# A two-layer graph kernel: one block for all four stages, and the root of layer 1's edges moved from GpSimd to VectorE

## The chip, the cores and the metric

The kernel runs on one core of one Trainium2 chip. The metric is the device time of one execution in microseconds, the median over several executions. A profile of one execution stands beside it.

## What is computed

Two message-passing layers over the same 25,000 edges (sorted by their target) and 100,000 nodes of 160 features (64 scalars and 32 vectors of three components). Each layer makes a message for every edge, adds the messages at the edge's target, and normalises x plus the layer's result over the features:

```python
x = _layernorm(x + _L0_gnn_ref(x, node_vec1, edge_attr_4, edge_attr_8, ..., src, dst), axis=-1)
x = _layernorm(x + _L1_gnn_ref(x, node_vec1, src, dst, edge_attr_4, edge_attr_64, ...), axis=-1)
...
def _layernorm(x, axis=-1, eps=1e-05):
    m = jnp.mean(x, axis=axis, keepdims=True)
    v = jnp.var(x, axis=axis, keepdims=True)
    return (x - m) / jnp.sqrt(v + eps)
```

Layer 1's messages need the normalised result of layer 0 at each edge's source, so the reciprocal root of variance plus eps stands once for every edge of layer 1.

## The kernel before

The 25,000 edges are 196 tiles of 128, worked as 98 pairs of tiles; the nodes are 196 groups of 512 rows. There are four stages, and each is an object with one program for each engine (`Engines`):

- `prepare` turns the indices, finds equal targets (`same`), loads and scales the weights, clears `agg0` and gathers `a_src`, the node attribute of each edge's source.
- `edges0` makes layer 0's messages pair by pair. GpSimd (POOL) gathers the sources' rows of x and adds each pair's totals into `agg0` by an indirect DMA (line 597); SP stores the rows for the nodes of the sources in `ybase` and clears `agg1`.
- `edges1` makes layer 1's messages. For each pair POOL gathers two tiles from `agg0` (line 925) and scatters two tiles of totals into `agg1` (line 946). VectorE (DVE) makes `y`, its mean and variance (`layer0`, lines 1101 to 1123), POOL raises the variance of two pairs at a time to the power -0.5 (`root`, line 934), DVE normalises (`norm`, lines 1125 to 1136), TensorE (PE) turns and multiplies, ScalarE (ACT) copies out of PSUM, and DVE forms the products (`product`) and the vector part of the messages (`vectors_out`). The attributes of the edges are loaded as four columns and reordered by three copies on DVE (`attributes`, lines 1138 to 1142).
- `nodes` goes over all nodes and finishes both layers.

`run` puts two stages into a block: each engine's program of the first, then that of the second. There are two blocks, `prepare` with `edges0` and `edges1` with `nodes`. At the end of a block all engines meet.

The order within a stage is written by hand. `passes(engine, count, stages)` runs through the pairs; in pass p each entry (lead, function) is called for pair p + lead, in the order of the list. The loop body holds six passes, and the passes at both ends are written out. On each engine the instructions run in that order, and named semaphores hold an instruction until its inputs are there or its output buffer is free. Some lists of `edges1`:

```python
passes(sp, PAIRS, [(5, load), (3, load_edges)])                                               # line 909
passes(pool, PAIRS, [(-1, scatter), (5, gather(0)), (5, gather(1)), (4, root)])               # line 949
passes(dve, PAIRS, [(1, attributes), (1, product), (2, norm), (4, layer0), (0, vectors_out)]) # line 1188
```

So in one pass POOL scatters pair p - 1 and gathers pair p + 5. A scatter waits until the scatters of the pair before have landed, because two pairs may add to the same row. A gather of pair q waits until `y` of pair q - 2 is made (two buffers of `agg`).

Of the kernel before, what the change touches and what calls it, by code (L numbers as in the profile page):

```python
# [6 lines left out]
F32 = mybir.dt.float32  # L7
BF16 = mybir.dt.bfloat16
I32 = mybir.dt.int32
# [78 lines left out]
def build(nc, t):  # L88

    with ExitStack() as whole:  # L90
# [13 lines left out]
        keep("a_src", [P, TILES])  # L104
# [23 lines left out]
        e1, scattered = edges1(nc, e1_ctx, t, k, bank, wide)  # L128
        with ExitStack() as ctx:
            prep, prepared = prepare(nc, ctx, t, k, bank, wide)  # L130
            e0 = edges0(nc, ctx, t, k, bank, wide, prepared)
            run(nc, prep, e0)
        node = nodes(nc, nodes_ctx, t, k, wide, other, [fore, mids], scattered)
        run(nc, e1, node)


def run(nc, a, b):

    with nc.Block() as block:

        @block.sync
        def _(sp):
            a.sync(sp)
            b.sync(sp)

        @block.gpsimd
        def _(pool):
            a.gpsimd(pool)
            b.gpsimd(pool)

        @block.tensor
        def _(pe):
            a.tensor(pe)
            b.tensor(pe)

        @block.scalar
        def _(act):
            a.scalar(act)
            b.scalar(act)

        @block.vector
        def _(dve):
            a.vector(dve)
            b.vector(dve)

# [320 lines left out]
def edges0(nc, ctx, t, k, bank, wide, prepared):  # L486
# [47 lines left out]
    def sync(sp):  # L534
# [31 lines left out]
        sp.wait_ge(s["zd"], 2 * 16 * NZ)  # L566
# [256 lines left out]

    return Engines(sync, gpsimd, tensor, scalar, vector)


def edges1(nc, ctx, t, k, bank, wide):
# [45 lines left out]
    names = ("passed half a2 idx in0 in1 yin0 yin1 ein0 ein1 al y st mv var rstd ra x1 ye xTp eTp xT eT f h1p h1 wp wa wb m0 m1 "  # L873
# [15 lines left out]
    def sync(sp):  # L889
# [6 lines left out]
        def load_edges(q):  # L896
            if not first(q, 2):
                sp.wait_ge(s["ye"], q.g - 1)
                sp.wait_ge(s["eTp"], q.g - 1)
            for name, to in (("edge_attr_4", e4), ("edge_attr_64", e64)):  # L900
                if last(q):
                    e = 2 * (PAIRS - 1) * P
                    sp.dma_start(to[:, q.h, 0, :], t[name][e:e + P, :]).then_inc(s[f"ein{q.h}"], 16)
                    sp.dma_start(to[0:TAIL, q.h, 1, :], t[name][e + P:EDGES, :]).then_inc(s[f"ein{q.h}"], 16)
                else:
                    v = t[name][bass.ds(q.g * (2 * P), 2 * P), :].rearrange("(j p) c -> p j c", j=2)
                    sp.dma_start(to[:, q.h, :, :], v).then_inc(s[f"ein{q.h}"], 16)

        passes(sp, PAIRS, [(5, load), (3, load_edges)])

    def gpsimd(pool):
        pool.memset(half[:, :], -0.5).then_inc(s["half"], 1)
        pool.wait_ge(s["half"], 1)

# [34 lines left out]
        passes(pool, PAIRS, [(-1, scatter), (5, gather(0)), (5, gather(1)), (4, root)])  # L949

    def tensor(pe):
        ident = k["ident"]

# [8 lines left out]
        def turn_edges(q):  # L962
            pe.wait_ge(s[f"ein{q.h}"], (q.u + 1) * 32 + 32 * last(q))
# [57 lines left out]
        def add_up(q):  # L1021
            pe.wait_ge(s["msg"], q.g + 1)
            pe.wait_ge(s["eqs"], q.g + 1)
            if not first(q, 1):
# [5 lines left out]
        passes(pe, PAIRS, [(1, linear), (2, turn_edges), (-1, add_up), (0, turn_mid), (2, network1),  # L1030
                           (0, out), (2, turn), (2, network2)])

    def scalar(act):
# [49 lines left out]

        def sources(q):
# [444 lines left out]
```

## Time and profile before

| | us |
|---|---|
| median of 3 executions | 2877.31 (2870.36 to 2890.04) |
| the profiled execution | 2874.62 |
| its span, first to last instruction | 2872.9 |
| busy: PE, DVE, ACT, POOL | 2398.8, 2289.0, 1777.2, 2378.9 |
| DMA moved | 521.97 MB, mean 182 GB/s |

A row of the timeline has the start, the duration, the engine, the line, the operation with its output and inputs, and in brackets how long the engine had been idle before it and what ended that. "issue" there means that the profile shows nothing that the engine waited for. A name that ends in q (POOLq) is that engine's sequencer.

### The profile page before, as it was taken

How to read it: one execution, taken by the hardware profiler on the slowest of the kernel's cores; microseconds unless marked ns; L12 is line 12 of the kernel's file. 1: busy time of each engine (PE TensorE's matmuls, PEld its weight loads, DVE VectorE, ACT ScalarE, POOL GpSimd, SP SyncE). 2: the span in 40 equal slices, each digit the busy share in tenths (PEclk: the TensorE clock that was granted, in tenths of full speed). 3: DMA queues.
4: the chain of work that ended last, by engine and by line, in shares of the span. 5: the costliest groups of instructions: out<-in, count | busy, mean ns of one | idle time of the engine just before them, and what ended most of it. 6: DMA issues, size and time to landing. Idle time of an engine off the chain costs nothing.

```text
span 2872.9 us, 68676 instructions
## 1 busy us (share of the span) xinstructions
PE 2398.8 (83%) x14998; PEld 2020.5 (70%) x14998; DVE 2289.0 (80%) x9604; ACT 1777.2 (62%) x4904; POOL 2378.9 (83%) x2228
## 2 busy tenths in 40 slices
PE   2323887888885788888888789999999999999997
PEld 1113776777774576777777678888888888888886
DVE  7992455455553899999999779999999999999998
ACT  1211444444443344444444469999999999999998
POOL 6777787788885688888888689999999999999997
PEclk9999999999997899999999999999999999999999
DMA  5894887788886455555555456666666666666664
GB/s 204 351 328 93 192 201 185 189 199 203 199 199 147 79 85 84 84 83 84 85 84 84 84 183 227 224 230 226 224 224 228 227 224 225 227 226 225 225 226 169
DMA packets 401150, 521.97 MB, mean 182 GB/s; under 512 B 174666, under 2 KB 256848, under 8 KB 401104
## 3 DMA queue, kind: packets, MB, share of 16 engines
q1 hardware_dynamic: 292816, 452.80, 46.7%
q0 software_dynamic: 81536, 67.80, 17.6%
q10 hardware_dynamic: 26752, 0.86, 0.6%
q8 instruction: 15, 0.25, 0.0%
q14 instruction: 31, 0.25, 0.0%
HBM read 263.43 MB, written 257.40 MB: 181 GB/s over the span
## 4 chain that ended last, share of the span: by engine, by line
DVE 46%; issue 9%; PE 5%; POOL 3%; DMA 2%; DVEq 1%; ACT 1%; POOLq 0%; ACTq 0%
DVE n_stats L1460 13%; DVE n_y L1480 6%; DVE n_z L1500 6%; DVE n_mv L1465 4%; DVE pair L1491 4%; DVE pair L1488 2%; POOL d_agg L946 2%; DVE g_y L1108 2%; DVE g_x L1134 2%; DMA g_agg<-d_agg,g_idx 2%; DVE g_stats L1113 1%; PE pair L1026 1%; POOL g_agg L925 1%; DVE g_msg L1184 1%; DVE g_qy L1180 1%
## 5 line engine op out<-in xcount | busy, mean ns | idle before, releaser
L1372 PE MATMUL pair<-n1w,n_x1T 128*128 128x192 f32 (+2 forms) x2352 | 406.2, 322 | 0.0
L1432 ACT ACTIVATE n_x<-n_y,n_shift,n_rstd 128x160 f32<-128x160 f32 x784 | 344.2, 509 | 94.9 <-POOL n_shift L1320 94.7
L946 POOL DMA_INDIRECT d_agg<-g_total,g_rows x196 | 317.2, 1618 | 87.9 <-issue 70.4
L597 POOL DMA_INDIRECT d_agg<-total,rows x196 | 313.4, 1599 | 86.6 <-issue 50.3
L1372 PE MATMUL pair<-n0w,n_xT 128*128 128x160 f32 (+3 forms) x2352 | 365.8, 305 | 14.2 <-DVE n_y L1480 12.6
L1372 PEld LDWEIGHTS pair<-n1w,n_x1T 128*128 128x128 f32 x2352 | 348.8, 191 | 21.4
L1372 PEld LDWEIGHTS pair<-n0w,n_xT 128*128 128x128 f32 x2352 | 338.9, 191 | 25.1 <-issue 12.8
L1318 POOL TENSOR_TENSOR n_rstd<-n_var,n_half 128x8 f32<-128x8 f32 (+1 forms) x199 | 324.1, 1628 | 26.3 <-DVE n_var L1471 20.7
L1441 ACT ACTIVATE n_res<-n_z,n_shift,n_rstd 128x160 f32<-128x160 f32 x784 | 343.8, 511 | 2.7 <-POOL n_shift L1320 2.7
L1333 POOL TENSOR_TENSOR n_b<-n_b,n_x 128x640 f32<-128x640 f32 x196 | 304.0, 1551 | 15.4
L1397 PE MATMUL pair<-n_s,ident 128*128 128x384 f32 x784 | 285.4, 486 | 0.0
L1480 DVE SCALAR_TENSOR_TENSOR n_y<-pair,n_a,n_b 128x160 f32<-128x160 f32 x784 | 246.9, 378 | 37.6 <-POOL n_b L1333 16.2
L1330 POOL TENSOR_TENSOR n_b<-n_s,n_al 128x640 f32<-128x640 f32 x196 | 245.6, 1253 | 15.4
L925 POOL DMA_INDIRECT g_agg<-d_agg,g_idx x196 | 197.7, 1009 | 60.8 <-issue 54.7
L582 POOL DMA_INDIRECT xs<-in_x,idx x196 | 195.7, 998 | 59.7 <-issue 59.7
L803 DVE TENSOR_TENSOR qy<-pair,ay 128x192 f32<-128x192 f32 x98 | 35.1, 358 | 263.5 <-ACT msg L738 263.5
L309 POOL DMA_INDIRECT a_src<-in_node_vec,src x182 | 179.1, 984 | 67.3 <-issue 57.9
L1460 DVE BATCH_NORM_STATS2 n_stats<-n_z 128x6 f32<-128x160 f32 x784 | 197.0, 314 | 6.7
L1414 ACT ACTIVATE n_gate<-pair,n_a 128x96 f32<-128x96 f32 x784 | 196.3, 325 | 0.9 <-PE pair L1372 0.9
L1460 DVE BATCH_NORM_STATS2 n_stats<-n_y 128x6 f32<-128x160 f32 x784 | 193.7, 310 | 0.1
L1500 DVE TENSOR_TENSOR n_z<-pair,n_x 128x640 f32<-128x640 f32 x196 | 161.7, 825 | 12.9 <-ACT n_res L1441 0.7
L325 PE MATMUL pair<-ident,spread 128*128 128x128 f32 x196 | 65.1, 436 | 127.9 <-DVE same L401 123.7
(195 smaller groups left out, 6559.4 us busy)
## 6 DMA issues: line engine op xcount, KB each, us to landing
d_agg<-zero SPq DMA_DIRECT2D x196, 384.0 KB
n_s<-d_agg SPq DMA_DIRECT2D x196, 384.0 KB, 4.1
d_agg<-zero SPq DMA_DIRECT2D x98, 644.0 KB
n_s<-d_agg SPq DMA_DIRECT2D x196, 322.0 KB, 3.5
n_x<-in_x SPq DMA_DIRECT2D x196, 320.0 KB, 3.0
out<-n_res SPq DMA_DIRECT2D x196, 320.0 KB, 2.2
d_ybase<-yb SPq DMA_DIRECT2D x98, 160.0 KB
g_yb<-d_ybase SPq DMA_DIRECT2D x98, 160.0 KB, 2.2
```

What stands on the lines that cost most here:

```text
L597: pool.indirect_dma_start(t["agg0"], at, total[:, q.h, j, :], None, compute_op=ALU.add).then_inc(s[f"sc{q.h}"], 16)
L946: pool.indirect_dma_start(t["agg1"], at, total[:, q.h, j, :], None, compute_op=ALU.add).then_inc(s[f"sc{q.h}"], 16)
L1318: pool.tensor_tensor(rstd[:, q.h, lo:hi], var[:, lo:hi], half[:, lo:hi], ALU.pow).then_inc(s["rstd"], 1)
L1330: pool.tensor_tensor(b[:, q.h, :, :], s0[:, q.h3, :, 0:FEAT], al[:, :].unsqueeze(2).to_broadcast([P, J, FEAT]), ALU.mult).then_inc(s["al"], 1)
L1333: pool.tensor_tensor(b[:, q.h, :, :], b[:, q.h, :, :], x[:, q.h3, :, :], ALU.add).then_inc(s["b"], 1)
L1372: return pe.matmul(o[:, d, c0:c0 + width], xTs[:, chunk * P:chunk * P + P], w[:, at:at + width], start=start, stop=stop, skip_group_check= ...
L1397: pe.matmul(pres[q.h][:, d, :], ident[:, :], rows(s1[:, q.h, 2 * d:2 * d + 2, :]), start=True, stop=False, skip_group_check=True)
L1432: ins = act.activation(x1[:, q.h3, j, :], y[:, q.h, j, :], ACT.Identity, bias=shift[:, q.h, J + j:J + j + 1], scale=rstd[:, q.h, J + j:J + ...
L1441: ins = act.activation(res[:, q.h, j, :], z[:, q.h, j, :], ACT.Identity, bias=shift[:, 1 - q.h, j:j + 1], scale=rstd[:, 1 - q.h, j:j + 1])
L1460: ins = dve.bn_stats(stats[:, j, :], of)
L1480: ins = dve.scalar_tensor_tensor(y[:, q.h, j, :], yp[:, j // 2, FEAT * (j % 2):FEAT * (j % 2) + FEAT], a1(q, j), b[:, q.h, j, :], ALU.mult ...
L1500: dve.tensor_tensor(four(z[:, q.h, :, :]), pr[:, :, :, V:AGG1], four(x1[:, q.h3, :, :]), ALU.add).then_inc(s["z"], 1)
```

## The change

There are two parts. `run` now puts all four stages into one block, so that an engine goes on from `edges0` to `edges1` as soon as its own program allows. What the meeting of the engines had guarded is now guarded by waits on named semaphores: POOL's first scatter of `edges1` waits until `agg1` is cleared, PE's first transpose waits for the last message of `edges0`, and its first `add_up` for the last total. SP no longer waits for the clearing at the end of `edges0`. POOL still waits there for its own scatters.

In `edges1` the root leaves POOL. DVE computes it for three pairs at a time from a first guess by integer arithmetic on the bits and three rounds of Newton's iteration, cut into `root_a`, `root_b` and `root_c`, which stand in three successive passes. The normalisation becomes four ACTIVATE instructions for each pair on ACT. The reordering copies on DVE go: SP loads the four columns and, by one more DMA, columns 1 and 2 again behind them. `y` and `ye` get six buffers, and gathers and `y` run eight and seven pairs ahead. On PE `turn` moves in front of `network1` and `out`, and on ACT `turned` in front of `network`.

```diff
-        run(nc, e1, node)
+        run(nc, prep, e0, e1, node)
...
         passes(sp, PAIRS, [(-1, clear(0, "total0")), (3, load), (1, store), (0, clear(1, "msgp"))])
-        sp.wait_ge(s["zd"], 2 * 16 * NZ)
         sp.wait_ge(s["ybo0"], 16 * (PAIRS // 2))
...
-            for name, to in (("edge_attr_4", e4), ("edge_attr_64", e64)):
+            for name, to, c0, n in (("edge_attr_4", ye[:, q.h6, :, 0:4], 0, 4), ("edge_attr_4", ye[:, q.h6, :, 4:6], 1, 2),
+                                    ("edge_attr_64", e64[:, q.h, :, :], 0, 64)):
...
-        passes(sp, PAIRS, [(5, load), (3, load_edges)])
+        passes(sp, PAIRS, [(8, load), (3, load_edges)], 5)
...
-        def root(q):
-
-            if q.h == 1:
-                pool.wait_ge(s["var"], q.g + 1)
-                if not first(q, 2):
-                    pool.wait_ge(s["ra"], q.g - 1)
-                pool.tensor_tensor(rstd[:, :, :], var[:, :, :], half[:, :].rearrange("p (g j) -> p g j", g=2),
-                                   ALU.pow).then_inc(s["rstd"], 1)
-
         def scatter(q):
 
+            if first(q, 1):
+                pool.wait_ge(*added["cleared"])
...
-        passes(pool, PAIRS, [(-1, scatter), (5, gather(0)), (5, gather(1)), (4, root)])
+        passes(pool, PAIRS, [(-1, scatter), (8, gather(0)), (8, gather(1))])
...
     def tensor(pe):
         ident = k["ident"]
+        pe.wait_ge(*added["msg"])
...
-        passes(pe, PAIRS, [(1, linear), (2, turn_edges), (-1, add_up), (0, turn_mid), (2, network1),
-                           (0, out), (2, turn), (2, network2)])
+        passes(pe, PAIRS, [(1, linear), (2, turn_edges), (-1, add_up), (0, turn_mid), (2, turn), (2, network1),
+                           (0, out), (2, network2)])
...
+        def norm(q):
+
+            act.wait_ge(s["off"], q.u3 + 1)
+            if not first(q, 2):
+                act.wait_ge(s["xTp"], q.g - 1)
+            for j in range(2):
+                for of, c0, n in ((0, S * j, S), (S, 2 * S + VC * j, VC)):
+                    ins = act.activation(x1[:, q.h, c0:c0 + n], y[:, q.h6, j, of:of + n], ACT.Identity,
+                                         bias=off[:, q.h6 // 3, q.h3, j:j + 1],
+                                         scale=ra[:, q.h6 // 3, q.h3, j:j + 1])
+            ins.then_inc(s["x1"], 1)
...
-        passes(act, PAIRS, [(6, sources), (1, targets), (1, weights), (2, edges_turned), (-1, summed), (0, mid_turned), (2, network),
-                            (0, scalars_out), (2, turned), (0, equal)], 5)
+        passes(act, PAIRS, [(9, sources), (1, targets), (1, weights), (2, edges_turned), (-1, summed), (0, mid_turned), (2, turned),
+                            (2, network), (3, norm), (0, scalars_out), (0, equal)], 5)
...
-            dve.tensor_scalar(var[:, q.h, :], mv[:, q.h, :, 1], EPS, None, ALU.add).then_inc(s["var"], 1)
-
-        def norm(q):
-
-            dve.wait_ge(s["rstd"], q.u + 1)
-            dve.tensor_tensor(ra[:, :], rstd[:, q.h, :], k["a_src"][:, bass.ds(q.g * 2, 2)], ALU.mult).then_inc(s["ra"], 1)
...
-        def attributes(q):
-            dve.wait_ge(s[f"ein{q.h}"], (q.u + 1) * 32 + 32 * last(q))
-            dve.tensor_copy(ye[:, q.h, :, 0:3], e4[:, q.h, :, 1:4])
-            dve.tensor_copy(ye[:, q.h, :, 3:5], e4[:, q.h, :, 1:3])
-            dve.tensor_copy(ye[:, q.h, :, 5:6], e4[:, q.h, :, 0:1]).then_inc(s["ye"], 1)
+        def iterate(q, i):
+
+            old, new = rounds[i]
+            dve.tensor_tensor(sq[:, :], old, old, ALU.mult).then_inc(s["step"], 1)
+            dve.wait_ge(s["step"], q.u3 * N + 3 * i + 2)
+            dve.tensor_tensor(t1[:, :], sq[:, :], neg[:, :], ALU.mult).then_inc(s["step"], 1)
+            dve.wait_ge(s["step"], q.u3 * N + 3 * i + 3)
+            dve.scalar_tensor_tensor(new, t1[:, :], 1.5, old, ALU.add, ALU.mult).then_inc(s["step"], 1)
+
+        def root_a(q):
+
+            if q.h3 == 2 or last(q):
+                dve.wait_ge(s["mv"], q.g + 1)
+                dve.tensor_scalar(var[:, :], mv[:, q.h6 // 3, :, 1], EPS, None, ALU.add).then_inc(s["var"], 1)
+                dve.wait_ge(s["var"], q.u3 + 1)
+                dve.tensor_scalar(seed[:, :], var[:, :].bitcast(I32), -0.5, float(0x5F3759DF), ALU.mult, ALU.add)
+                dve.tensor_scalar(neg[:, :], var[:, :], -0.5, None, ALU.mult).then_inc(s["step"], 1)
+                dve.wait_ge(s["step"], q.u3 * N + 1)
+                iterate(q, 0)
...
-        passes(dve, PAIRS, [(1, attributes), (1, product), (2, norm), (4, layer0), (0, vectors_out)])
+        passes(dve, PAIRS, [(5, root_c), (1, product), (7, layer0), (0, vectors_out), (6, root_b), (7, root_a)])
```

`root_b` is the second round of `iterate`; `root_c` is the third, then `ra` (root times `a_src`) and `off` (mean times minus `ra`).

POOL, in the loop of `edges1`, from one pair's scatter to the next (d_agg from g_total is the scatter, g_agg the gather, g_rstd the root). Before:

```order
L946 DMA d_agg<-g_total,g_rows 100352x192 x2
L920 ISA
L922 REGISTER_ALU
L925 DMA g_agg<-d_agg,g_idx 128x161 x2
L934 TENSOR_TENSOR g_rstd<-g_var,g_half 128x4
L942 ISA
```

and of the change:

```order
L951 DMA d_agg<-g_total,g_rows 100352x192 x2
L932 ISA
L934 REGISTER_ALU
L937 DMA g_agg<-d_agg,g_idx 128x161 x2
L944 REGISTER_ALU
```

The root that stood behind every second pair's gathers is gone, and nothing takes its place on this engine.

DVE, between one pair's message (g_qy, g_msg) and the next pair's products (g_ca). Before:

```order
L1180 TENSOR_TENSOR g_qy<-pair,g_ye 128x192
L1184 TENSOR_TENSOR g_msg<-g_qy,pair 128x2x3x32
L1140 COPY g_ye<-g_e 128x2x3
L1141 COPY g_ye<-g_e 128x2x2
L1142 COPY g_ye<-g_e 128x2
L1151 TENSOR_TENSOR g_ca<-pair,g_ye 128x192
```

and of the change, where `root_b` ends a pass and `root_c` begins the next:

```order
L1224 TENSOR_TENSOR g_qy<-pair,g_ye 128x192
L1228 TENSOR_TENSOR g_msg<-g_qy,pair 128x2x3x32
L1150 TENSOR_TENSOR g_sq<-g_r 128x6
L1152 TENSOR_TENSOR g_t<-g_sq,g_neg 128x6
L1154 SCALAR_TENSOR_TENSOR g_r<-g_t,g_r 128x6
L1150 TENSOR_TENSOR g_sq<-g_r 128x6
L1152 TENSOR_TENSOR g_t<-g_sq,g_neg 128x6
L1154 SCALAR_TENSOR_TENSOR g_rstd<-g_t,g_r 128x6
L1183 TENSOR_TENSOR g_ra<-g_rstd,a_src 128x6
L1185 SCALAR_TENSOR_TENSOR g_off<-g_mv,g_ra 128x6
L1195 TENSOR_TENSOR g_ca<-pair,g_ye 128x192
```

The three copies of every pair are gone. Eight instructions of the root stand there in one pass of three, the six of `root_a` in another, and in the third nothing stands there.

ACT, around the copy of the turned messages (g_midT, g_mid3T) and the scalar part of the message (g_msg). Before:

```order
L1063 COPY g_midT<-pair 128x512
L1065 COPY g_mid3T<-pair 96x256
L1050 ACTIVATE g_hid<-pair 128x128
L1071 COPY g_msg<-pair 128x2x96
L1038 COPY g_xT<-pair 128x384
L1082 CAST g_eq<-same 128x384
```

and of the change:

```order
L1071 COPY g_midT<-pair 128x512
L1073 COPY g_mid3T<-pair 96x256
L1046 COPY g_xT<-pair 128x384
L1058 ACTIVATE g_hid<-pair 128x128
L1099 ACTIVATE g_x<-g_y,g_off,g_ra 128x64
L1099 ACTIVATE g_x<-g_y,g_off,g_ra 128x96
L1099 ACTIVATE g_x<-g_y,g_off,g_ra 128x64
L1099 ACTIVATE g_x<-g_y,g_off,g_ra 128x96
L1079 COPY g_msg<-pair 128x2x96
L1090 CAST g_eq<-same 128x384
```

The copy g_xT and the four instructions of the normalisation now stand ahead of g_msg, for which DVE's `vectors_out` waits.

## Rows read from the trace of the kernel before

**Rows 1.** Busy time in stretches of `edges0`, `edges1`: PE, PEld, DVE, ACT, POOL, PEclk, DMA, GB/s.

```profile
620.00:860.00 240.00, 201.19 (x1382) 175.39 (x1381) 128.50 (x487) 116.97 (x372) 193.64 (x150) 1.00 0.85 201
...
1000.00:1600.00 600.00, 514.21 (x3221) 423.20 (x3222) 552.03 (x2377) 287.44 (x933) 490.93 (x382) 1.00 0.51 84
```

**Rows 2.** Timeline of POOL, one pair in the middle of `edges1`.

```profile
1205.75 1.62 POOL L946 DMA_INDIRECT d_agg<-g_total,g_rows  x1 [0.43 <-issue]
1207.68 1.62 POOL L946 DMA_INDIRECT d_agg<-g_total,g_rows  x1 [0.30 <-issue]
1209.61 1.01 POOL L925 DMA_INDIRECT g_agg<-d_agg,g_idx  x1 [0.30 <-issue]
1210.92 0.98 POOL L925 DMA_INDIRECT g_agg<-d_agg,g_idx  x1 [0.30 <-issue]
1211.93 1.04 POOL L934 TENSOR_TENSOR g_rstd<-g_var,g_half 128x4 f32<-128x4 f32 x1
1213.17 1.64 POOL L946 DMA_INDIRECT d_agg<-g_total,g_rows  x1 [0.20 <-issue]
```

**Rows 3.** Timeline of POOL in `edges0`, two first scatters six pairs apart.

```profile
667.29 1.63 POOL L597 DMA_INDIRECT d_agg<-total,rows  x1 [0.39 <-ACT total L744]
...
705.90 1.62 POOL L597 DMA_INDIRECT d_agg<-total,rows  x1 [0.37 <-ACT total L744]
```

**Rows 4.** Timeline of DVE, one pass in the middle of `edges1`.

```profile
1203.24 0.36 DVE L1151 TENSOR_TENSOR g_ca<-pair,g_ye 128x192 f32<-128x192 f32 x1
...
1206.12 0.15 DVE L1128 TENSOR_TENSOR g_ra<-g_rstd,a_src 128x2 f32<-128x2 f32 x1
1206.31 1.07 DVE L1134 TENSOR_SCALAR g_x<-g_y,g_mv,g_ra 128x64 f32<-128x64 f32 x4
1207.28 0.15 DVE L1105 TENSOR_TENSOR g_al<-g_agg,g_a 128x2 f32<-128x2 f32 x1
...
1209.17 0.17 DVE L1123 TENSOR_SCALAR g_var<-g_mv 128x2 f32<-128x2 f32 x1
1209.25 0.35 DVE L1180 TENSOR_TENSOR g_qy<-pair,g_ye 128x192 f32<-128x192 f32 x1
...
1209.93 0.15 DVE L1140 COPY g_ye<-g_e 128x6 f32<-128x6 f32 x1
...
1210.26 0.36 DVE L1151 TENSOR_TENSOR g_ca<-pair,g_ye 128x192 f32<-128x192 f32 x1
```

**Rows 5.** Timeline of PE in the same pass: its two waits.

```profile
1203.08 0.59 PE L1026 MATMUL pair<-g_msg,g_eq 128*128 128x192 f32 x2 [0.42 <-DVE g_msg L1184]
...
1205.74 0.46 PE L1013 MATMUL pair<-out1a,g_midT 128*128 128x128 f32 x2 [0.55 <-ACT g_midT L1063]
```

**Rows 6.** Timeline of ACT in the same pass, around its wait for `out`.

```profile
1205.54 0.28 ACT L1050 ACTIVATE g_hid<-pair 128x128 f32<-128x128 f32 x1
1207.54 0.32 ACT L1071 COPY g_msg<-pair 128x192 f32<-128x192 f32 x1 [1.71 <-PE pair L1017]
```

**Rows 7.** Group by line and shape: the normalisation in `nodes`, on ACT.

```profile
L1432 ACT ACTIVATE n_x<-n_y,n_shift,n_rstd 128x160 f32<-128x160 f32 x784 | 344.2, 509 | 94.9 <-POOL n_shift L1320 94.7
```

**Rows 8.** Timeline of POOL at both ends of `edges1`.

```profile
923.25 1.56 POOL L597 DMA_INDIRECT d_agg<-total,rows  x1 [0.30 <-issue]
...
932.99 1.03 POOL L925 DMA_INDIRECT g_agg<-d_agg,g_idx  x1 [0.98 <-ACT g_idx L1087]
...
964.86 1.62 POOL L946 DMA_INDIRECT d_agg<-g_total,g_rows  x1 [7.43 <-issue]
...
1645.73 1.55 POOL L946 DMA_INDIRECT d_agg<-g_total,g_rows  x1 [2.85 <-DMA d_agg<-g_total,g_rows]
...
1651.92 1.55 POOL L946 DMA_INDIRECT d_agg<-g_total,g_rows  x1 [2.78 <-DMA d_agg<-g_total,g_rows]
```

**Rows 9.** Timeline of DVE while `edges1` fills: pair 0's `y` and products.

```profile
937.25 0.68 DVE L1108 SCALAR_TENSOR_TENSOR g_y<-g_agg,g_al,g_yb 128x160 f32<-128x160 f32 x2
...
948.03 0.36 DVE L1151 TENSOR_TENSOR g_ca<-pair,g_ye 128x192 f32<-128x192 f32 x1 [1.87 <-PE pair L977]
```

More of the change, by code:

```diff
@@ L103, in build @@
         keep("row", [P, TILES], I32)
-        keep("a_src", [P, TILES])
+        keep("a_src", [P, TILES + 2])
         keep("w0s", [P, 2 * S])
@@ L127, in build, with run @@
         nodes_ctx = whole.enter_context(ExitStack())
-        e1, scattered = edges1(nc, e1_ctx, t, k, bank, wide)
+        added = {}
+        e1, scattered = edges1(nc, e1_ctx, t, k, bank, wide, added)
         with ExitStack() as ctx:
             prep, prepared = prepare(nc, ctx, t, k, bank, wide)
-            e0 = edges0(nc, ctx, t, k, bank, wide, prepared)
-            run(nc, prep, e0)
+            e0 = edges0(nc, ctx, t, k, bank, wide, prepared, added)
         node = nodes(nc, nodes_ctx, t, k, wide, other, [fore, mids], scattered)
-        run(nc, e1, node)
-def run(nc, a, b):
+        run(nc, prep, e0, e1, node)
+def run(nc, a, b, c, d):
     with nc.Block() as block:
@@ L144, in _ @@
             b.sync(sp)
+            c.sync(sp)
+            d.sync(sp)
         @block.gpsimd
@@ L483, in prepare, with edges0 @@
     return Engines(sync, gpsimd, tensor, scalar, vector), prepared
-def edges0(nc, ctx, t, k, bank, wide, prepared):
+def edges0(nc, ctx, t, k, bank, wide, prepared, added):
     sb, sem = phase(nc, ctx)
@@ L962, in turn_edges @@
         def turn_edges(q):
-            pe.wait_ge(s[f"ein{q.h}"], (q.u + 1) * 32 + 32 * last(q))
+            pe.wait_ge(s[f"ein{q.h}"], (q.u + 1) * 48 + 48 * last(q))
             if not first(q, 1):
@@ L1021, in add_up @@
         def add_up(q):
+            if first(q, 1):
+                pe.wait_ge(*added["total0"])
             pe.wait_ge(s["msg"], q.g + 1)
@@ new lines, in root_b, with root_c @@
+        def root_b(q):
+            if q.h3 == 2 or last(q):
+                dve.wait_ge(s["step"], q.u3 * N + 4)
+                iterate(q, 1)
+        def root_c(q):
+            if q.h3 == 2 or last(q):
+                at = q.h6 // 3
+                dve.wait_ge(s["step"], q.u3 * N + 7)
+                iterate(q, 2)
+                dve.wait_ge(s["step"], q.u3 * N + 10)
+                if not (isinstance(q.g, int) and q.g < 6):
+                    dve.wait_ge(s["x1"], q.u3 * 3 - 3)
+                to = ra[:, at, :, :].rearrange("p g j -> p (g j)")
+                dve.tensor_tensor(to, rstd[:, :], k["a_src"][:, bass.ds(q.u3 * 6, 6)], ALU.mult).then_inc(s["step"], 1)
+                dve.wait_ge(s["step"], q.u3 * N + 11)
+                dve.scalar_tensor_tensor(off[:, at, :, :].rearrange("p g j -> p (g j)"), mv[:, at, :, 0], -1.0, to,
+                                         ALU.mult, ALU.mult).then_inc(s["off"], 1)
@@ L1144, in product @@
         def product(q):
+            dve.wait_ge(s[f"ein{q.h}"], (q.u + 1) * 48 + 48 * last(q))
             hs = hvp[:, 0:2 * S].rearrange("p (j n) -> p j n", j=2).unsqueeze(2).to_broadcast([P, 2, 2, S])
             hv = hvp[:, 2 * S:2 * HW].rearrange("p (j c u) -> p j c u", j=2, c=5)
-            yc = [ye[:, q.h, :, c:c + 3].unsqueeze(3).to_broadcast([P, 2, C, V]) for c in range(3)]
-            y0 = ye[:, q.h, :, 5:6].to_broadcast([P, 2, 96])
-            dve.wait_ge(s["ye"], q.g + 1)
+            yc = [ye[:, q.h6, :, c + 1:c + 4].unsqueeze(3).to_broadcast([P, 2, C, V]) for c in range(3)]
```

72 lines of the change are left out of this document (39 added, 33 removed).

## The prediction

> **What bounds the kernel now.** I read the busy times by stretch first, since the four stages have different limits and the change touches only the third and the way into it. In `edges1` DVE is busy for 552.03 of 600 us, PE for 514.21, POOL for 490.93 and ACT for 287.44 [rows 1]. By these sums DVE bounds the stage. The timeline of POOL shows more. Its four DMA instructions stand 0.30 us apart, in which POOL waits for nothing that the profile shows, and the root starts at once behind the last of them [rows 2]. With these gaps POOL is full too: from 1205.75 to 1213.17 the pair with a root takes 7.42 us, and every part of it is an instruction or such a gap. So I count a gap with its instruction. The last view is the timeline of DVE, where one pass runs from 1203.24 to 1210.26, 7.02 us, nearly without a hole [rows 4]. POOL's first scatters of the first and the last pair are at 964.86 and 1651.92 [rows 8], that is 687.06 / 97 = 7.08 us a pair. Two engines bound the stage at once, and a change to one alone would be worth little.
>
> The end of the stage is POOL's last scatter. `nodes` starts behind it on POOL, and the change leaves that stage as it is, so I take the whole kernel to move by as much as this scatter moves.
>
> **POOL without the root.** A pair is then two scatters and two gathers with a gap each: 2 x (1.62 + 0.30) + (1.01 + 0.30) + (0.98 + 0.30) = 6.43 us [rows 2]. That POOL can run at this pace is seen in `edges0`, which has the same four instructions and no root: six pairs in 705.90 - 667.29 = 38.61 us, or 6.44 each [rows 3].
>
> **DVE.** A pass is now `product` from 1203.24 to 1206.12 (2.88 us), the normalisation to 1207.28 (1.16), `layer0` to 1209.25 (1.97), `vectors_out` to 1209.93 (0.68) and the copies to 1210.26 (0.33) [rows 4]. The normalisation, the copies and the 0.08 us of the variance go. What stays is 2.88 + 1.89 + 0.68 = 5.45 us. The root adds fourteen small instructions for three pairs. Eleven follow a result that they wait for; the nearest rows are `ra` and what waits for it, 1206.31 - 1206.12 = 0.19 us apart. Three follow without such a wait, 0.08 us as between 1209.17 and 1209.25 [rows 4]. 11 x 0.19 + 3 x 0.08 = 2.33 us, or 0.78 a pair. The bounds are fourteen at 0.08 (0.37 a pair) and fourteen at the 0.36 us of the widest product (1.68 a pair). I take 0.78, since its rows have the same tiny shapes: 6.23 us a pair, between 5.82 and 7.13.
>
> **PE.** 600 us hold 600 / 7.08 = 85 pairs, so 514.21 / 85 = 6.05 us of work a pair [rows 1]. It waits twice a pass, 0.42 us for DVE's message and 0.55 us for ACT's copy of the turned messages [rows 5]. The first should shrink with DVE's pass. `turn` now stands in front of the second and fills most of it. I take 6.05 + 0.15 = 6.2; without that cover it is 6.6.
>
> **ACT.** It works 287.44 / 85 = 3.4 us a pair [rows 1]. The four new instructions read one operand each for bias and scale, as those of `nodes` do: 344.2 / 784 = 0.44 us each in a row at 160 columns [rows 7]. With 64 and 96 columns I take 0.38, so 1.5 us; bounds are 4 x 0.28 = 1.1 us from the plain ACTIVATE [rows 6] and 4 x 0.51 = 2.0 us. ACT has room in total. But the four stand in front of `g_msg`, in a wait that is now 1.71 us long [rows 6], where the copy `g_xT` moves in too. 1.5 + 0.4 fills the wait and delays `g_msg` by 0.2 us. That is hidden: g_msg ends at 1207.86 and DVE takes it up at 1209.25, 1.4 us later [rows 4, 6].
>
> **SP and the DMAs.** One more DMA of small rows a pair goes to SP's queue, which has 6.4 us for four. The DMA engines are busy at 0.51 here and at 0.85 in `edges0`, which keeps 6.44 all the same [rows 1, 3]. I count it as nothing; without that room it would be a wait of `product`.
>
> So POOL has 6.43 us, DVE 6.23, PE 6.2, and they wait for each other in a ring. I take 6.5 us a pair as long as gathers remain.
>
> **The handover.** POOL still waits for its last scatter of `edges0`. It starts at 923.25 and ends at 924.81, and a scatter lands 2.78 us after its end [rows 8]. So the first gather can start at 927.6 instead of 932.99, a gain of 5.4 us. The fill gets longer. On SP the first load of the attributes stands behind the `ybase` load that waits for `y` of pair 3, where before it was that of pair 0. `y` of pair 0 was done 937.25 + 0.68 = 937.93, and the products of pair 0 began at 948.03, 10.1 us later [rows 9]. `y` of pair 3 comes three pairs of gathers later, at 2.6 us each by rows 2 and a little more for the two buffers: 8.4 us. The root for three pairs is done meanwhile. Passes in the fill are shorter than before, which gives some 2.4 us back until the first scatter. So the first scatter comes 31.87 + 6 us after the first gather [rows 8], at 965.5 instead of 964.86. With 2 or 10 in place of 6 it is 961.5 or 969.5. The block's end, taken alone, is spent on the deeper run-up.
>
> **The sum.** Gathers run out eight pairs ahead now. So 89 scatters follow at 6.5 us and 8 at the pace of scatters alone, which wait for each other: 1651.92 - 1645.73 = 6.2 us [rows 8]. 965.5 + 89 x 6.5 + 8 x 6.2 = 1593.6, which is 58.3 us before 1651.92. From the profiled execution's 2874.62 that gives 2816.3. This execution lies 2.7 us below the median of the runs, from which the same sum gives 2819.0. I forecast 2818.
>
> **Where a rule is weighed.** A scatter takes 1.62 us while DVE works and 1.55 us at the end, where DVE has nothing to do [rows 2, 8]. The Trainium skill, "SBUF — State Buffer", section "SBUF: two separate sides", says that VectorE in certain modes, fp32 copies within SBUF among them, keeps GpSimd from writing the descriptors of its DMAs, and that one side blocks the other fully. By that rule it would matter that DVE loses three copies and the normalisation, and POOL's instructions would shrink; the rows leave 0.07 us for it. It is a rival below.
>
> **The rivals.**
>
> A. The ring costs more than 0.07 us a pair. For it: before, the pair with a root took 7.42, so the pair without one took 2 x 7.08 - 7.42 = 6.74, 0.31 above POOL's own 6.43. PE at 6.2 to 6.6 is close. Against it: DVE was full at the time, and in `edges0` the ring costs nothing. At 6.75 the last scatter comes at 965.5 + 600.8 + 49.6 = 1615.9, and the time is 2839.
>
> B. DVE stays the bound, because its small dependent instructions cost more than in the rows. At 7.0 a pair the last scatter is at 1638.1 and the time 2861. It needs 1.55 us a pair for the root, twice my value.
>
> C. Slower: the normalisation makes ACT late for `g_msg`, and the ring through it sets the pace. Before, a message ended as PE took it up (1203.08 - 0.06) and the next `g_msg` ended at 1207.86; with 0.68 + 0.1 us for `vectors_out` the ring is 5.6 us. The time of the four beyond 1.3 us (1.71 less the copy) adds to it. It passes 7.08 when they take 1.3 + 1.5 = 2.8 us, 0.7 each. At 0.8 each the ring is 7.5 us: 965.5 + 667.5 + 8 x 7.5 = 1693, and the time 2916. Against it: 0.51 us is the longest such row, alone [rows 7].
>
> D. POOL's scatters shrink to 1.55 with DVE less busy: 2 x 0.07 x 89 = 12 us less than the forecast, 2806.
>
> **How the numbers follow.** The forecast has a chance of 0.66, A 0.17, B 0.08, C 0.06, D 0.03. The forecast's own range, from 6.43 to 6.6 us a pair with either fill, is 2806 to 2829. The range goes from D's gain with a short fill, 2802, to A's at 6.85, 2850. A measurement of this kernel tells about 1%, 29 us, from no change. Faster by over 1% are the forecast, D and three quarters of A, 0.82; within 1% the rest of A and B, 0.12; slower by over 1% is C, 0.06.
>
> **What would show it.** In the profile after, POOL's first scatters in `edges1` should lie 6.4 to 6.6 us apart with gaps of 0.30 to 0.4 and the last near 1594; a gap of POOL that another engine ends in every pass would be A. The root's instructions should lie about 0.19 us apart, and DVE should have holes of 0.2 to 0.3 us in a pass; if it has none, it is B. ACT's four should take 1.5 us, and DVE should not wait for `g_msg` for long; if it does, C. The first gather should be at 927 to 928 and the first scatter at 962 to 970. Should `edges1` keep 7 us a pair with POOL idle, the reading of POOL's gaps as full time was wrong.

## The result, and the profile after

The kernel after takes 2848.93 us (median of 8, 2837.48 to 2867.67) against 2877.19 us of the kernel before (8 executions beside it): a ratio of 0.990, with a 95% interval of 0.987 to 0.9925. That is 28 us less, where the forecast was 59 us less. The profiled execution takes 2848.31 us. The gain is real and about half of what was forecast, near the time of rival A.

Busy time in the middle of `edges1` (columns as in [rows 1]: PE, PEld, DVE, ACT, POOL, PEclk, DMA, GB/s):

```profile
1000.00:1600.00 600.00, 521.14 (x3380) 449.75 (x3380) 493.91 (x2072) 412.23 (x1327) 454.91 (x345) 1.00 0.56 89
```

Against [rows 1] DVE falls from 552.03 to 493.91 us and POOL from 490.93 to 454.91, while ACT rises from 287.44 to 412.23. Now no engine is full by its busy time. So the stage waits somewhere, and the views of single engines must tell where.

POOL at both ends of `edges1` in the kernel after, answering to [rows 8]:

```profile
923.20 1.56 POOL L606 DMA_INDIRECT d_agg<-total,rows  x1 [0.30 <-issue]
927.42 1.02 POOL L937 DMA_INDIRECT g_agg<-d_agg,g_idx  x1 [2.66 <-issue]
...
965.42 1.62 POOL L951 DMA_INDIRECT d_agg<-g_total,g_rows  x1 [7.29 <-ACT g_total L1085]
...
1598.78 1.56 POOL L951 DMA_INDIRECT d_agg<-g_total,g_rows  x1 [6.38 <-ACT g_total L1085]
...
1623.82 1.56 POOL L951 DMA_INDIRECT d_agg<-g_total,g_rows  x1 [2.81 <-DMA d_agg<-g_total,g_rows]
```

The first gather at 927.42 and the first scatter at 965.42 were forecast at 927.6 and 965.5. The last pair's scatter was forecast at 1593.6 and starts at 1623.82, 30.2 us later. Of its 97 intervals the first 89 take 603.9 us, 6.785 each and not 6.5: 25.4 us. The last eight take 54.5 us, 6.8 each and not 6.2, because one of them is 9.8 us long (the scatter at 1598.78 waits 6.38 us for its total): 4.9 us. Those two terms are the whole miss up to this scatter. From there to the end the kernel after takes 1.6 us longer (1222.6 against 1221.0).

Two pairs on POOL in the middle of the stage, answering to [rows 2]:

```profile
1204.57 1.62 POOL L951 DMA_INDIRECT d_agg<-g_total,g_rows  x1 [0.72 <-issue]
1206.49 1.72 POOL L951 DMA_INDIRECT d_agg<-g_total,g_rows  x1 [0.30 <-issue]
1208.52 1.02 POOL L937 DMA_INDIRECT g_agg<-d_agg,g_idx  x1 [0.30 <-issue]
1209.85 0.98 POOL L937 DMA_INDIRECT g_agg<-d_agg,g_idx  x1 [0.30 <-issue]
1211.19 1.62 POOL L951 DMA_INDIRECT d_agg<-g_total,g_rows  x1 [0.37 <-issue]
...
1218.09 1.62 POOL L951 DMA_INDIRECT d_agg<-g_total,g_rows  x1 [0.71 <-issue]
```

The four DMA instructions and their gaps of 0.30 us are as before. Ahead of a pair's first scatter POOL waits longer than such a gap. Before, this stood at every second pair, the one without a root in front of it (0.43 us at 1205.75 in [rows 2], 0.20 at the other), 0.37 us on average over pairs 20 to 84. Now it stands at every pair, 0.36 to 0.99 us and 0.59 on average. The view calls it "issue", so it names no releaser.

DVE in that time, in the second of these pairs, answering to [rows 4]:

```profile
1212.74 0.16 DVE L1128 TENSOR_TENSOR g_al<-g_agg,g_a 128x2 f32<-128x2 f32 x1 [1.12 <-DMA g_agg<-d_agg,g_idx]
...
1214.88 0.41 DVE L1228 TENSOR_TENSOR g_msg<-g_qy,pair 128x192 f32<-128x192 f32 x1
1215.17 0.15 DVE L1160 TENSOR_SCALAR g_var<-g_mv 128x6 f32<-128x6 f32 x1
1215.36 0.17 DVE L1162 TENSOR_SCALAR g_seed<-g_var 128x6 int32<-128x6 int32 x1
1215.43 0.17 DVE L1163 TENSOR_SCALAR g_neg<-g_var 128x6 f32<-128x6 f32 x1
1215.63 0.17 DVE L1150 TENSOR_TENSOR g_sq<-g_seed 128x6 f32<-128x6 f32 x1
```

The root's instructions start 0.19 to 0.20 us apart, and 0.07 us where they follow without a wait, as forecast. But `layer0` waits 1.12 us for a gather.

ACT in that time, answering to [rows 6]:

```profile
1211.51 1.49 ACT L1099 ACTIVATE g_x<-g_y,g_off,g_ra 128x64 f32<-128x64 f32 x4
1212.98 0.32 ACT L1079 COPY g_msg<-pair 128x192 f32<-128x192 f32 x1
...
1216.62 0.48 ACT L1085 COPY g_total<-pair 128x384 f32<-128x384 f32 x1 [1.72 <-PE pair L1036]
```

The normalisation takes 1.49 us (forecast 1.5), and `g_msg` follows at once, ready 1.2 us before DVE takes it up at 1214.52. Most of this margin is DVE's own wait of 1.12 us for the gather. ACT has a wait of 1.72 us of its own ahead of the total. PE waits in between for the message:

```profile
1215.34 0.59 PE L1034 MATMUL pair<-g_msg,g_eq 128*128 128x192 f32 x2 [0.74 <-DVE g_msg L1228]
```

These rows form a ring over two pairs. Take the scatter of pair 35 at 1204.57. Behind it on POOL stand the gathers of pair 44, the second at 1209.85 (5.28 us later). Its rows have landed for DVE at 1212.74 (2.89). On DVE `layer0` of pair 44 stands in front of the message of pair 37, which ends at 1215.29 (2.55). PE adds it up and ACT starts on the total at 1216.62 (1.33) and ends at 1217.10 (0.48). POOL starts the scatter of pair 37 at 1218.09 (0.99). The sum is 13.52 us for two pairs, 6.76 each, which is the pace that the stage has.

That the sum equals the pace proves nothing by itself: it is the time from one scatter to another, and any way between the two adds up to it. What speaks for a ring is that DVE, PE and ACT each stand idle here until the link before them ends (1.12, 0.74 and 1.72 us), and that the links have nearly the same lengths in the kernel before, where the pace was another. There, beside [rows 2, 4]:

```profile
1204.33 0.98 POOL L925 DMA_INDIRECT g_agg<-d_agg,g_idx  x1 [0.30 <-issue]
1209.64 0.42 DVE L1184 TENSOR_TENSOR g_msg<-g_qy,pair 128x192 f32<-128x192 f32 x1
1211.47 0.48 ACT L1077 COPY g_total<-pair 128x384 f32<-128x384 f32 x1 [1.48 <-PE pair L1028]
1218.52 0.48 ACT L1077 COPY g_total<-pair 128x384 f32<-128x384 f32 x1 [1.48 <-PE pair L1028]
1219.83 1.61 POOL L946 DMA_INDIRECT d_agg<-g_total,g_rows  x1 [0.52 <-issue]
```

From a scatter to the second gather behind it 5.17 us (1205.75 to 1210.92), from a gather to `layer0` 2.95 (1204.33 to 1207.28), to the end of the message 2.78 (1210.06), to the total 1.41 (1211.47), its copy 0.48, and 0.83 from its end to the scatter (1219.00 to 1219.83): 13.62 us, or 6.8 a pair. This is an estimate from one row for each link, the shorter one where POOL's root or DVE made another wait longer, and the experiments below test it.

The Trainium skill, "DMA: Bandwidth & Descriptors", section "Anatomy of one DMA — SWDGE (gpsimd) path", says that a DMA of GpSimd has a fixed cost of about 2 us, most of it the wait until the write is confirmed. By this trace a gather takes longer than that, the movement of its data included: the one at 1209.85 is used 2.89 us after its start. It holds POOL for 0.98 of them. No run here shortened the other 1.91 us; the experiments below let more pairs be under way meanwhile.

### The profile page after: what moved, and what is told of

It reads as the page before. It is cut to its first block, busy times and chain, and to the rows that moved or that the text cites. A ratio compares the mean times of both kernels' runs of the same rounds, so it can differ in the third digit from the quotient of the medians.

```text
span 2846.4 us, 68961 instructions
## 1 busy us (share of the span) xinstructions
PE 2390.2 (84%) x14998; PEld 2032.6 (71%) x14998; DVE 2201.9 (77%) x9185; ACT 1900.1 (67%) x5296; POOL 2324.6 (82%) x2178
## 4 chain that ended last, share of the span: by engine, by line
DVE 38%; issue 21%; POOL 16%; DMA 7%; PE 6%; DVEq 1%; ACT 1%; POOLq 1%; ACTq 0%; SPq 0%
DVE n_stats L1504 13%; DVE n_y L1524 6%; DVE n_z L1544 6%; POOL d_agg L951 4%; DVE n_mv L1509 4%; POOL g_agg L937 4%; DVE pair L1535 4%; POOL d_agg L606 4%; POOL xs L591 3%; DMA xs<-in_x,idx 2%; DVE pair L1532 2%; DMA d_agg<-total,rows 2%; DMA d_agg<-g_total,g_rows 1%; DMA g_agg<-d_agg,g_idx 1%; DVEq L1524 1%
## 5 line engine op out<-in xcount | busy, mean ns | idle before, releaser
L1352 POOL TENSOR_TENSOR n_ga<-n_gate,n_a 128x384 f32<-128x384 f32 x196 | 162.0, 826 | 13.3 <-ACT n_gate L1458 13.3
```

## The experiments

Three theories stood at the start. T1: the ring above. T2: a scatter waits for the landing of the scatter before it. T3: DVE's root is still uneven, eight instructions in one pass, six in another and none in the third. In all profiled executions `edges0` has the same code, but its scatters take from 637.1 us (one block alone, 283.5 to 920.6) to 656.2 us (two tables, 281.8 to 938.0). So a time can hide ten microseconds of `edges1`, and I compare the stretch of `edges1` from the first gather to the last pair's scatter, and the pace in it, both in the one profiled execution of each kernel:

| kernel | median us | ratio to before | stretch us | us a pair |
|---|---|---|---|---|
| before | 2877.19 | | 718.9 | 7.08 |
| after | 2848.93 | 0.990 [0.987, 0.9925] | 696.4 | 6.79 |
| third buffer | 2843.59 | 0.989 [0.986, 0.993] | 683.2 | 6.66 |
| later scatter | 2844.48 | 0.989 [0.987, 0.991] | 684.2 | 6.66 |
| block alone | 2866.11 | 0.998 [0.995, 1.000] | 717.1 | 7.07 |
| two blocks | 2853.35 | 0.992 [0.990, 0.994] | 695.3 | 6.77 |
| even root | 2855.41 | 0.992 [0.9885, 0.9955] | 695.2 | 6.75 |
| third buffer, even root | 2850.13 | 0.989 [0.984, 0.994] | 686.0 | 6.67 |
| two tables | 2847.43 | 0.986 [0.980, 0.992] | 685.6 | 6.75 (pairs 20 to 85) |
| short root | 2848.38 | 0.990 [0.984, 0.996] | 694.6 | 6.78 |
| two tables, third buffer | 2814.24 | 0.977 [0.973, 0.981] | 655.3 | 6.49 (pairs 20 to 85) |
| third buffer, later scatter | 2827.82 | 0.980 [0.977, 0.984] | 676.8 | 6.60 |
| gathers first | 2834.15 | 0.982 [0.9785, 0.986] | 680.8 | 6.63 |
| before, gathers first | 2885.25 | 1.001 [0.999, 1.004] | 722.0 | 7.09 |

Each ratio is against executions of the kernel before on the same chip. The pace is the last pair's scatter less the first's, over 97. With two tables the last pairs run at 5.7 us, so there the middle is given; in the same pairs the kernel after has 6.75 and the third buffer 6.66. The four kernels in which theory T1 has the same ring of two pairs (after, two blocks, even root, short root) lie within 1.8 us in the stretch.

### The two parts of the change apart

Block alone is the kernel before with `run(nc, prep, e0, e1, node)` and the named waits. Two blocks is the kernel after with `run` as it was.

```diff
-        run(nc, e1, node)
+        run(nc, prep, e0, e1, node)
```

> The kernel before with the one block and the three named waits alone; layer 1's edges stay as they were. By the prediction's working the first gather starts at 927.5 instead of 933.0 and the run-up is as long as before, so 5 us less than the kernel before, 2872 us (0.998), and 7.08 us a pair. The rival is that the meeting of the engines cost nothing because the run-up waits for other things: the same time as before, 0 us.

> The changed layer 1 in two blocks as before: the root on DVE and all that goes with it, without the one block. By the prediction's working the first gather is back at 933 and the first scatter about 5 us later than in the changed kernel, at 971, with the changed kernel's 6.77 us a pair; so 5 us more than the changed kernel, 2854 us (0.992 of the kernel before). The rival, that the early start is worth nothing because the fill is set by the loads: 2849 us.

Both came out near what was expected, the block alone by its ratio. The block alone leaves the pace as it was, and the new `edges1` in two blocks has the pace of the kernel after. From the last scatter of `edges0` to the first gather two blocks take 9.6 us and one block 4.2 (927.42 - 923.20). So the block's end gave back the 5.4 us of the forecast. The deeper run-up took them again: from the first gather to the first scatter 38.0 us pass, against 31.9 before. What remains of the gain is the pace: 97 intervals take 658.4 us instead of 687.1. The parts of the new `edges1` were not run apart from each other.

### A third buffer, and a later scatter

```diff
-    agg = sb("g_agg", [P, 2, 2, AGG0])
+    agg = sb("g_agg", [P, 3, 2, AGG0])
...
-        passes(pool, PAIRS, [(-1, scatter), (8, gather(0)), (8, gather(1))])
+        passes(pool, PAIRS, [(-1, scatter), (9, gather(0)), (9, gather(1))])
```

> The changed kernel with a third buffer for the gathered rows (agg), gathers nine pairs ahead instead of eight. Theory 1, the ring through POOL and DVE: a gather of one pass is used by layer0 in the next, its message's total is scattered in the pass after that, and the gather behind this scatter begins the next round, 13.4 us for two pairs in the profile after, so 6.7 us a pair. With one more buffer layer0 never waits for a gather, the ring is a pass longer, and first scatters lie 6.4 to 6.5 us apart; 89 x 0.3 = 27 us less than the changed kernel, about 2822 us, 0.981 of the kernel before. Theory 2, the landing of scatters: each pair's scatter waits until the last one has landed, 1.62 + 0.30 + 1.60 + 3.2 = 6.7 us; the buffer changes nothing, 6.77 us a pair and 2849 us. Theory 3, DVE's uneven root: the pass with root_b and root_c takes DVE 6.76 us by itself; with the buffer DVE can even that out only in part, 6.6 us a pair, about 2835 us.

The later scatter has a third buffer of totals instead, and this list:

```diff
-        passes(pool, PAIRS, [(-1, scatter), (8, gather(0)), (8, gather(1))])
+        passes(pool, PAIRS, [(-2, scatter), (8, gather(0)), (8, gather(1))])
```

> The changed kernel with the scatter of a pair one pass later on POOL (lead -2), with three buffers for the totals. Theory 1, the ring through POOL and DVE: the total is there long before its scatter, the ring is cut at another place than by a third gather buffer, and the pace falls to 6.4 to 6.5 us a pair; the last pair's scatter comes one pass later, so about 2824 us. Theory 2, the landing of scatters: the chain from scatter to scatter is as it was, 6.77 us a pair and 2849 to 2855 us. Theory 3, DVE's uneven root: about 6.6 us a pair, 2838 us.

By the time, T1 seemed to fail in both: 2843.59 and 2844.48 us, hardly below the kernel after. The traces say otherwise. Either edit makes the ring three pairs long, and the stretch is 12 to 13 us shorter. The total of a pair is now ready 7.0 and 7.4 us (medians) before its scatter starts, so the ring no longer holds the scatter. The times of the profiled executions did not show it, since `edges0` took 10.5 and 7.0 us longer in these two (652.8 and 649.3 us against 642.3). Whether that holds for the other executions no trace shows. What failed is the size: I expected 6.5 us a pair behind the ring, and it is 6.66.

### Is it the root on DVE?

```diff
-        passes(dve, PAIRS, [(5, root_c), (1, product), (7, layer0), (0, vectors_out), (6, root_b), (7, root_a)])
+        passes(dve, PAIRS, [(1, product), (8, layer0), (0, vectors_out), (6, root_c), (7, root_b), (8, root_a)])
```

with gathers nine ahead, and ten ahead where the third buffer is added.

> The three parts of the root stand behind the message's sum in three different passes (so no two of them fall between two messages), and the gathers start one pair earlier; the fill is one pass longer, so the first scatter is near 975 us as with the third buffer. Theory T3 (the root still makes DVE uneven: with parts b and c between the same two messages it takes 6.76 us, with part a 6.55 us, with none 5.05 us, and only the short one has room to wait): each pass takes 6.12 us on DVE, so the pace falls from 6.79 to 6.5 us a pair: 975 + 97 x 6.5 = 1605.5 for the last scatter against 1623.8, so 2831 us. Theory T1 (ring of gather, message, sum, scatter and next gather) and theory T2 (a scatter waits for the landing of the one before): the pace stays 6.75 to 6.8, 975 + 97 x 6.77 = 1631.7, so 2857 us.

> The third buffer of gathered rows and the even root together; gathers start two pairs earlier, so the first scatter is near 984 us. If the third buffer took T1's share (6.79 to 6.66 us a pair, as measured) and T3's unevenness is the rest, the pace falls to POOL's own 6.45 us: 984 + 97 x 6.45 = 1609.7, so 2835 us. If T2 holds what is left, the pace stays 6.65: 984 + 97 x 6.65 = 1629, so 2854 us.

The short root leaves out the second and third Newton round, so the normalisation is less exact.

> Two of the three Newton rounds of the root are left out (6 of 11 small DVE operations in every three pairs, 1.2 us), so the normalisation is less exact; the order of everything else is the kernel after's, with the same fill. T3: the longest stretch between two messages falls from 6.76 to 5.6 us, the pace to 6.5 us, so 2821 us. T1 and T2, in which DVE has slack enough: the pace stays 6.75 to 6.79, so 2845 to 2849 us.

T3 falls in all three: 6.75 us with the even root, and 6.67 with the third buffer whether the root is even or not. The short root gives DVE 21 us less to do in 560 us (442.57 against 463.85), and the pace stays. Where this time goes is seen in the view of waits, DVE's wait for a gather in this stretch, in the kernel after:

```profile
DVE g_al L1128 <- DMA g_agg<-d_agg,g_idx: 22.9, 28, 3.2
...
DVE g_al L1128 <- issue: 12.7, 16, 1.1
```

and with the short root:

```profile
DVE g_al L1128 <- DMA g_agg<-d_agg,g_idx: 35.5, 42, 2.8
...
DVE g_al L1128 <- issue: 26.1, 29, 1.3
```

What DVE saves it waits longer for the same gather: 61.6 us against 35.6 (us in total, times, longest).

### Is it the landing of the scatter before?

```diff
-            if not first(q, 1):
-                pool.wait_ge(s[f"sc{1 - q.h}"], (q.u + q.h) * 32)
+            if not first(q, 2):
+                pool.wait_ge(s[f"sc{q.h}"], q.u * 32)
...
-                pool.indirect_dma_start(t["agg1"], at, total[:, q.h, j, :], None,
+                pool.indirect_dma_start(t[("agg1", "agg1b")[q.h]], at, total[:, q.h, j, :], None,
```

> Odd pairs add their sums into a table of their own, which is neither cleared nor read later, so half of the edges' sums of layer 1 are left out of the output; in return a scatter waits for the landing of the pair before the last instead of the last one. Nothing else differs from the kernel after. T2: the wait of 0.7 us ahead of a pair's first scatter goes, the pace falls to 6.5 us a pair, last scatter 965.4 + 97 x 6.5 = 1595.9, so 2821 us. T1 and T3: the scatter's wait was only where other slack showed, the pace stays 6.75 to 6.79, so 2845 to 2849 us.

As the only cause T2 falls: from pair 20 to 85 the pace is 6.75 us, as in the kernel after. The wait ahead of the scatter stays too, in every second pair:

```profile
1208.44 0.48 ACT L1085 COPY g_total<-pair 128x384 f32<-128x384 f32 x1 [1.68 <-PE pair L1036]
1209.91 1.62 POOL L951 DMA_INDIRECT d_agg<-g_total,g_rows  x1 [0.71 <-issue]
```

In this kernel the scatter doesn't wait for the last landing, so what is left is its own total: 0.99 us pass from the end of ACT's copy (1208.92) to the start of the scatter. Over pairs 20 to 84 it is 0.8 to 1.1 us here and 0.8 to 1.2 in the kernel after. That hand-over belongs to the ring.

### Both at once, and the order alone

> The third buffer of gathered rows and the second table together (odd pairs' sums of layer 1 are left out of the output, as in the run with two tables). From the first gather to the last scatter the kernel before took 718.9 us, the kernel after 696.4, the one with a third buffer 683.2 and the one with two tables 685.6 (most of whose gain stands in the last pairs). If the third buffer took away the ring of two pairs and the landing of the scatter before is what holds the pace then (T2 as second bound), the pace falls from 6.66 to POOL's own 6.5 us: 38 + 97 x 6.5 = 668 us. If a chain through ACT, PE and DVE holds it, the pace stays 6.65: 683 us.

The pace from pair 20 to 85 is 6.49 us, and POOL stands in no wait at all (timeline, from one pair's scatter to the next; over pairs 20 to 84 no gap ahead of a first scatter is above 0.31 us):

```profile
1201.24 1.62 POOL L951 DMA_INDIRECT d_agg<-g_total,g_rows  x1 [0.31 <-ACT g_total L1085]
1203.17 1.58 POOL L951 DMA_INDIRECT d_agg<-g_total,g_rows  x1 [0.30 <-issue]
1205.05 1.02 POOL L937 DMA_INDIRECT g_agg<-d_agg,g_idx  x1 [0.30 <-issue]
1206.38 0.98 POOL L937 DMA_INDIRECT g_agg<-d_agg,g_idx  x1 [0.30 <-issue]
1207.66 1.61 POOL L951 DMA_INDIRECT d_agg1b<-g_total,g_rows  x1 [0.30 <-issue]
```

1207.66 - 1201.24 = 6.42 us, which is [rows 2] without the root. So the ring comes first and the landing second: with the ring away 6.66, with both away POOL's own pace. With two tables half of the sums go to another table, so it is the wait and the table together that this run takes away. PE, DVE and ACT follow at 6.49 us, so none of them was the bound.

The third buffer and the later scatter together make the ring four pairs long.

> Third buffer of gathered rows and third buffer of sums, gathers nine pairs ahead, scatters two behind: a ring from a scatter over the gather behind it to a later scatter then spans four passes of POOL. If the rest of the pace (6.66 us with either alone) is still this ring, it falls to 6.5 us: 668 us from the first gather to the last scatter. If the landing of the scatter before, or POOL with what else it waits for, is the bound, it stays 6.62 to 6.66, and the stretch 683 us plus the few us by which the later scatter lengthens its ends, 683 to 690 us.

It is 6.60 us a pair: between the two, nearer to the landing. The first fifty pairs run at 6.5, the later ones at 6.65; why the landing holds only these back is not settled.

In the last edit of the kernel after, only the lead changes and the buffers stay two:

```diff
-        passes(pool, PAIRS, [(-1, scatter), (8, gather(0)), (8, gather(1))])
+        passes(pool, PAIRS, [(-1, scatter), (9, gather(0)), (9, gather(1))])
...
-        passes(act, PAIRS, [(9, sources), (1, targets), (1, weights), (2, edges_turned), (-1, summed), (0, mid_turned), (2, turned),
+        passes(act, PAIRS, [(10, sources), (1, targets), (1, weights), (2, edges_turned), (-1, summed), (0, mid_turned), (2, turned),
```

> The kernel after with one edit in POOL's list: gathers nine pairs ahead in place of eight (ScalarE's copy of their indices ten ahead), with two buffers as before, so no memory is added. A gather then stands one pass of POOL earlier against the sums, and waits for DVE to have used the rows of two pairs before. If the ring of two pairs is what the third buffer removed, the order alone removes it too: pace 6.66, stretch 683 us from the first gather to the last scatter. If the buffer itself mattered (a gather waits for DVE), the pace stays 6.75 to 6.8, stretch 696 us.

The order alone does it: 6.63 us a pair and a stretch of 680.8 us, no worse than with the third buffer. One pair on POOL, and the copy of the total that the last of these scatters takes (timelines):

```profile
1296.76 0.48 ACT L1085 COPY g_total<-pair 128x384 f32<-128x384 f32 x1 [1.55 <-DMA d_agg<-g_total,g_rows]
...
1297.57 1.61 POOL L951 DMA_INDIRECT d_agg<-g_total,g_rows  x1 [0.43 <-issue]
1299.49 1.57 POOL L951 DMA_INDIRECT d_agg<-g_total,g_rows  x1 [0.31 <-issue]
1301.36 1.02 POOL L937 DMA_INDIRECT g_agg<-d_agg,g_idx  x1 [0.30 <-issue]
1302.69 1.15 POOL L937 DMA_INDIRECT g_agg<-d_agg,g_idx  x1 [0.30 <-issue]
1304.29 1.63 POOL L951 DMA_INDIRECT d_agg<-g_total,g_rows  x1 [0.45 <-issue]
```

The total of the pair is now ready some 7 us before its scatter starts (1297.24 to 1304.29). What remains of the wait is 0.13 and 0.15 us beyond the gap here, which by the run with two tables and the third buffer is the landing; with two tables this order was not run. Both this kernel and the one with two more buffers compute all that the reference does, and both beat the kernel after: 0.982 [0.9785, 0.986] and 0.980 [0.977, 0.984] of the kernel before, against 0.990 [0.987, 0.9925].

The same edit in the kernel before:

```diff
-        passes(pool, PAIRS, [(-1, scatter), (5, gather(0)), (5, gather(1)), (4, root)])
+        passes(pool, PAIRS, [(-1, scatter), (6, gather(0)), (6, gather(1)), (4, root)])
```

> The edit that took the ring away in the kernel after, made in the kernel before: gathers one pair further ahead in POOL's list, six in place of five (ScalarE's copy of their indices seven), nothing else. If before was held by DVE's 7.02 us a pass and POOL's root together, the ring of two pairs was hidden under them (it ran with about 0.5 us of room between a gather's landing and DVE), and the order alone gives nearly nothing: pace 7.02 to 7.08 us a pair, stretch from first gather to last scatter 714 to 719 us against 718.9, time 2871 to 2877 us. If the ring already set the pace before, it falls to 6.8 or less, the stretch to 692 us, and the time to about 2850 us; then the order, and not the root, was what the change should have moved.

It gives nothing: 1.001 [0.999, 1.004], 7.09 us a pair. The ring was hidden there under DVE's 7.02 us and POOL's root. Only the change uncovered it. The pairs without a root keep their time as well, 6.75 us on average over pairs 20 to 84 with either order, so the ring did not set that time.

## Why the prediction failed, and what of it held

- **POOL without the root**, 6.43 us a pair: right. It is the pace of the run in which POOL waits for nothing else (6.42 us in its rows, 6.49 on average).
- **DVE**, 6.23 us with 0.78 us for the root: right in its price (0.20 and 0.07 us between instructions; forecast 0.19 and 0.08). The 6.23 us themselves no run shows, as DVE waits in each; it is busy for 493.91 / 600 x 6.79 = 5.6 us a pair. Rival B falls with the price, and with the short root.
- **PE and SP**, 6.2 us and nothing: neither is the bound. PE works 521.14 / 600 x 6.79 = 5.9 us a pair, DVE waits 5.7 us in 560 for the attributes that SP loads, and all engines follow POOL at 6.49 us where the ring and the landing are away.
- **ACT**, 1.5 us for the normalisation and a hidden delay of `g_msg`: right (1.49 us). Where the ring and the landing are away, DVE waits for `g_msg` twice in 560 us, 2.0 us in total. Rival C falls.
- **The first gather and the first scatter**: right to 0.2 us, and by the way that was forecast: `y` of pair 3 ends at 941.10, SP's first load of the attributes follows at 941.50, and the products of pair 0 begin at 951.65, 10.5 us behind that `y` (forecast 10.1).
- **The ring, 6.5 us a pair**: this step failed. I took the fullest engine and added 0.07 us, because `edges0` with the same four instructions keeps 6.44 [rows 3]. The stage ran at 6.785 us over the 89 intervals of the sum. I did not add up the way round. It is 13.52 us for two pairs, 6.76 each, and its parts (a gather's landing, DVE's and PE's part, the hand-over to POOL) could be read in the trace of before, where they come to 6.8. A wait ahead of the first scatter even stood in [rows 2], 0.43 us, and I put 0.30 for it. Nor did I compare the lists. In `edges0` a gather is issued four pairs ahead and PE turns its rows two ahead (lines 607 and 691 of the kernel before), so by the lists its ring is three pairs long; in `edges1` they stand eight and seven ahead (before, five and four), and the ring is two pairs long. `edges0` was no witness for a pace that this ring sets. Nor does it keep 6.44: that is the pace of the six pairs of [rows 3], and over its 97 intervals the same trace has 639.19 / 97 = 6.59. Behind the ring there is a second wait that the sum did not have, the landing of the scatter before: 6.66 - 6.49 = 0.17 us a pair.
- **The last eight pairs**, 6.2 us each: 4.9 us too little. The last pairs' totals do not come evenly; one scatter waits 6.38 us for its total. The kernel before has such an interval of 10.36 us too (1622.90 to 1633.26), in a part of the trace that I did not put among the rows. Why the totals come late there was not tried.
- **Rival A** is what happened: forecast at 6.75 us a pair and 2839 us, measured 6.79 and 2848.9. That its 6.75 came so near is luck. It rested on the 6.74 us of the pair without a root before, which is twice the stage's 7.08 less 7.42; with the gathers one pair further ahead in the kernel before this pair kept its 6.75 us, so the ring had not set it. I set that argument aside since DVE was full then, and gave rival A a chance of 0.17. What it lacked was a mechanism, and the sum of the ring would have been one.
- **Rival D**: the scatters did not shrink. A first scatter takes 1.62 us in the kernel after too, although DVE lost its copies and the normalisation. The rule from the Trainium skill, "SBUF — State Buffer", section "SBUF: two separate sides", on VectorE holding back GpSimd's descriptors has no more room here than the 0.07 us that the rows of before left it: the last pairs' scatters, beside an idle DVE, take 1.56 us.

## What to carry to other kernels

When the fullest engine is relieved, the next bound may be no engine at all but a ring: add up the way from an instruction over all its hand-overs back to the same engine, and divide it by the number of turns that the program's order lets be under way. Here that number is the distance between where an order list issues a load and where it uses it, plus the lag of the scatter: 8 - 7 + 1 = 2. One step more of it, without any buffer, was worth another 16 us of the stage, and the same step was worth nothing while the engines were full. A stage with the same instructions is a witness for the pace only if its list has the same distances.

## What the runs showed that I had not expected

- From the end of ACT's copy to the start of the DMA instruction on POOL that waits for it 0.8 to 1.2 us pass in the kernel after, and 0.8 to 1.1 with two tables, where the instruction doesn't wait for the last landing. I had counted hand-overs as a gap of 0.30.
- A stage whose code is the same in all kernels, `edges0`, varies from 637 to 656 us. In the quicker execution 65 of the 97 intervals between pairs are below 6.5 us and 16 above 6.7; in the slower one 37 are below 6.5 and 48 above 6.7, in long stretches of 6.8 to 7.2. What starts and ends such a stretch was not tried.
- With two tables for the sums the last pairs run at 5.7 to 5.8 us instead of 6.2 to 6.3; a scatter doesn't wait for the landing of the pair before there.
